# First convolution of a two-layer graph network: scaling moved from VectorE to ScalarE, bias and input added on GpSimd

## The chip, the cores and the metric

The kernel runs on one core of a Trainium2 chip. The metric is the device time of one execution in microseconds (us); less is better. Engines: TensorE (PE in the profile, its weight loads PEld), VectorE (DVE), ScalarE (ACT), GpSimd (POOL) and SyncE (SP), which here only issues transfers.

## The reference, cut to what matters

128 graphs of 128 nodes with 128 features each pass through four blocks, each with a residual: a graph convolution, a gated mixture of four experts whose gate is a graph attention over 524288 edges, a second convolution, and a slice-and-scan block. The change touches the first line alone:

```python
def gnn(x, adj, weight, bias):
    d_inv_sqrt = (sum(adj, axis=-1) + 1e-05) ** (-0.5)
    adj_norm = d_inv_sqrt[..., :, None] * adj * d_inv_sqrt[..., None, :]
    support = einsum('bni,io->bno', x, weight)
    return einsum('bnm,bmo->bno', adj_norm, support) + bias

x = x + gnn(layernorm(x), adj, L0_gnn_weight, L0_gnn_bias)
```

So, of one graph: the mixed sums are scaled row by row by `d_inv_sqrt`, then the bias (a row of 128 numbers, the same for all nodes) and the block's input x are added. The result is x1, on which the gate's projections and the experts' hidden layers are computed.

## The kernel before, in words

The program is a row of stages. The first (`first_stage`, line 187 on) does two jobs at once. VectorE sorts the 524288 edges of the attention: a bitonic network of `min` and `max` instructions over `buf_a`, `buf_b` and `src` (`order` L671 and L672, `order_blocks` L678 and L679). From the thirteenth phase on, TensorE also transposes blocks of 512 columns (`turn`, L385) into the PSUM tiles `sort_bank`, and ScalarE copies them back (L471, L543, L551, L564 and more), each time while VectorE is at the other half. Around the sort, the same engines compute the first convolution, the table of node features and all experts' outputs, in units of four graphs (QUAD = 4, so 32 units).

That second job is cut into periods of 16 beats by hand. There are PERIODS = 34 periods; in period p the convolution runs on unit p (`new`), the gate's rows and the experts' hidden layer on unit p - 1 (`past`), the experts' outputs on unit p - 2 (`old`). Each engine has its own function `beat(i)`, and `due(n)` says how many beats have to be issued by the time that step n of the sort is issued (a step is one `min` or `max`; some three of them every two beats). The order on each engine is therefore fixed; the engines meet through semaphores only. The beats that matter:

- VectorE, beat 0: `bn_stats` of the new unit's x (L594), row sums of adj (L596), then a wait for `x_done` of the past unit and `bn_stats` of its result (L600), and the inputs of a square root (L606, L607). Beat 2: reciprocal of the roots (L610), scale and offset (L613 to L615). Beat 8: the lines that the change takes away (L617 to L625). Between the beats: the sort.
- ScalarE, beat 1: the square root (L482), with a load of its table before it. Beat 2: adjT out of PSUM (L487). Beat 3: `xs` of the new and `xn` of the past unit (L474), four instructions of 128x128 each. Beat 5: yT (L509). Beat 6: xnT (L513). Beat 8: the node rows (L519, L522). Beats 8 to 15: eight Gelu (L528), the first with a load of its table. The experts' outputs (L504) in beats 1, 3, 4, 5.
- TensorE, beat 4: the mixed sums into `mix_ps` (L417), after `x_done` of the unit before. Beat 6: times the weight, again into `mix_ps` (L431). Beat 7: gate's projections (L437). Beats 8 to 15: the hidden layer (L443). The experts' outputs (L393, L396) in beats 0, 2, 3, 4.
- SyncE: the loads of x and adj (L328, L331), one period ahead of their use; the stores of the experts' outputs, of adjT, of the result `xo` after `x_done` (L353) and of the node rows (L357).
- GpSimd: an iota at the start, then a wait until the sort is done, and three stores of the sorted edges (L372, L374).

After the stage come the window, attention, gate and lead stages, and the slice stage from 2990 us to the end, in which GpSimd runs two kinds of `tensor_tensor` of 128x512 (L1905, L1911).

Of the kernel before, what the change touches and what calls it, by code (L numbers as in the profile page):

```python
# [5 lines left out]
ALU = mybir.AluOpType  # L6
ACT = mybir.ActivationFunctionType
# [8 lines left out]
P = 128  # L16
QUAD = 4
# [175 lines left out]
def first_stage(nc, ident, t, x_out, node_rows, table, sorted_edges, shares, adj_turned, starts, chunk_block, base,  # L193
# [16 lines left out]
    units = graphs // QUAD  # L210
# [8 lines left out]
    with ExitStack() as ctx:  # L219
# [5 lines left out]
        with ExitStack() as nctx:  # L225
# [12 lines left out]
            osem = lambda n: nctx.enter_context(nc.semaphore(f"one_{n}"))  # L238
            turn_ps = pb("turn_ps", [P, QUAD, P])
            mix_ps = pb("mix_ps", [P, QUAD, P])  # L240
# [3 lines left out]
            bias_b = os("bias_b", [P, P])  # L244
# [9 lines left out]
            x_sb = os("x", [P, 2, QUAD, P])  # L254
            adj_sb = os("adj", [P, 2, QUAD, P])
            xo = os("xo", [P, 2, QUAD, P])
# [5 lines left out]
            inv = os("inv", [P, 3 * QUAD])  # L262
            scale = os("scale", [P, 2 * QUAD])
# [4 lines left out]
            act_out = os("act_out", [P, QUAD, P])  # L268
# [4 lines left out]
            weights_loaded, folded, b1_in_psum, b1_ready = (osem(n) for n in (  # L273
                "weights_loaded", "folded", "b1_in_psum", "b1_ready"))
# [3 lines left out]
            shares_stored = [osem(f"shares_stored{k}") for k in range(2)]  # L278
            table_stored = osem("table_stored")
            adjT_stored = osem("adjT_stored")  # L280
            (root_asked, root_ready, scaled, xs_ready, adjT_in_psum, adjT_ready, yT_in_psum, yT_ready, out_in_psum,
             x_done, xn_ready, xnT_in_psum, xnT_ready, rows_in_psum, rows_ready, hid_in_psum, hid_ready,
             share_in_psum, share_ready) = (osem(n) for n in (
# [15 lines left out]
            def wait_for(eng, s, n):  # L299
                if n > 0:  # L300
                    eng.wait_ge(s, n)
# [12 lines left out]
            with nc.Block() as block:  # L314
# [50 lines left out]
                @block.gpsimd  # L365
                def _(pool):
                    nc.gpsimd.iota(side_i[:, :], pattern=[[0, 1]], base=0, channel_multiplier=1).then_inc(side_ready, 1)
                    out = sorted_edges[0:n_edges].rearrange("(r q c) k -> q r (c k)", q=P, c=P)
                    for h in range(2):
                        pool.wait_ge(split, 2 * (h + 1))  # L370
                        rows = slice(h * 16, (h + 1) * 16)
                        pool.dma_start(out[:, rows], pairs[:, h * HALF_COLS:(h + 1) * HALF_COLS].rearrange(  # L372
                            "q (r c) k -> q r (c k)", c=P)).then_inc(stored, 16)
                    pool.dma_start(sorted_edges[n_edges:n_edges + CHUNK].rearrange("(p t) k -> p t k", t=TILES),  # L374
                                 pad[:, :, :]).then_inc(stored, 16)
# [93 lines left out]
                def _(act):  # L469
# [7 lines left out]
                    def beat(i):  # L477
                        period, b = divmod(i, BEATS)
                        new, past, old = (unit_at(period, lag) for lag in range(3))
                        if b == 1 and (new is not None or past is not None):  # L480
                            act.wait_ge(root_asked, period + 1)
                            nc.scalar.activation(root[:, :], root_in[:, :], ACT.Sqrt).then_inc(root_ready, 1)  # L482
                        if new is not None and b == 2:
                            act.wait_ge(adjT_in_psum, new + 1)
                            wait_for(act, yT_in_psum, new)
                            wait_for(act, adjT_stored, 16 * new)
                            nc.scalar.copy(adjT[:, :, :], turn_ps[:, :, :]).then_inc(adjT_ready, 1)  # L487
                        if b == 3 and (new is not None or past is not None):
                            act.wait_ge(scaled, period + 1)
                            if new is not None:  # L490
                                for j in range(QUAD):
                                    last = scaled_copy(xs[:, j], x_sb[:, new % 2, j], 0, j)
                                last.then_inc(xs_ready, 1)
                            if past is not None:
                                wait_for(act, xnT_in_psum, past)
                                for j in range(QUAD):
                                    last = scaled_copy(xn[:, j], xo[:, past % 2, j], QUAD, j)
                                last.then_inc(xn_ready, 1)
                        if old is not None and b in (1, 3, 4, 5):
                            j = (1, 3, 4, 5).index(b)  # L500
                            act.wait_ge(share_in_psum, old * QUAD + j + 1)
                            if j == 0:
                                wait_for(act, shares_stored[old % 2], 16 * (old // 2))
                            nc.scalar.copy(share[:, old % 2, j], share_ps[:, j % 2].rearrange("p e f -> p (e f)")).then_inc(  # L504
                                share_ready, 1)
                        if new is not None and b == 5:
                            act.wait_ge(yT_in_psum, new + 1)
                            wait_for(act, out_in_psum, new)
                            nc.scalar.copy(yT[:, :, :], mix_ps[:, :, :]).then_inc(yT_ready, 1)  # L509
                        if past is not None and b == 6:  # L510
                            act.wait_ge(xnT_in_psum, past + 1)
                            wait_for(act, hid_in_psum, past * HB)
                            nc.scalar.copy(xnT[:, :, :], turn_ps[:, :, :]).then_inc(xnT_ready, 1)  # L513
                        if past is not None and b == 8:
                            act.wait_ge(rows_in_psum, past + 1)
                            rows = node_rows[:, past * QUAD:(past + 1) * QUAD, :]
                            got = turn_ps[:, :, :].rearrange("p j c -> p (j c)")[:, 0:QUAD * PROJ].rearrange(
                                "p (j c) -> p j c", j=QUAD)
                            nc.scalar.copy(  # L519
                                rows[:, :, 0:FEATS].rearrange("p j (h c) -> p j h c", h=HEADS)[:, :, :, 0:EXPERTS],  # L520
                                got[:, :, 0:HE].rearrange("p j (h c) -> p j h c", h=HEADS))
                            nc.scalar.copy(rows[:, :, FEATS:NODE_ROW], got[:, :, HE:PROJ]).then_inc(rows_ready, 1)  # L522
                        if past is not None and b >= BEATS - HB:
                            k = b - (BEATS - HB)
                            act.wait_ge(hid_in_psum, past * HB + k + 1)
                            if k == 0:
                                wait_for(act, share_in_psum, past * QUAD)
                            nc.scalar.activation(hid[:, k], hid_ps[:, k % 2], ACT.Gelu,  # L528
                                                 bias=b1_sb[:, k:k + 1]).then_inc(hid_ready, 1)
# [47 lines left out]
                def _(dve):  # L577
# [7 lines left out]
                    def beat(i):  # L585
# [22 lines left out]
                        elif b == 2:  # L608
                            dve.wait_ge(root_ready, period + 1)
                            around.link(nc.vector.reciprocal(inv[:, :], root[:, :]))  # L610
                            wait_for(dve, xs_ready, min(period, units))
                            wait_for(dve, xn_ready, period - 1)
                            tt(scale[:, 0:QUAD], inv[:, 0:QUAD], inv[:, 2 * QUAD:], ALU.mult)  # L613
                            around.link(nc.vector.tensor_copy(scale[:, QUAD:], inv[:, QUAD:2 * QUAD]))
                            stt(out=offset[:, :], in0=moments[:, :, 0], scalar=-1.0, in1=scale[:, :], op0=ALU.mult,  # L615
                                op1=ALU.mult).then_inc(scaled, 1)
                        elif b == 8 and new is not None:  # L617
                            dve.wait_ge(out_in_psum, new + 1)
                            for j in range(QUAD):
                                last = stt(out=act_out[:, j], in0=mix_ps[:, j], scalar=inv[:, 2 * QUAD + j:2 * QUAD + j + 1],  # L620
                                           in1=bias_b[:, :], op0=ALU.mult, op1=ALU.add)
                            around.link(last)
                            wait_for(dve, x_stored[new % 2], 16 * (new // 2))
                            wait_for(dve, xn_ready, new - 1)
                            tt(xo[:, new % 2], act_out[:, :, :], x_sb[:, new % 2], ALU.add).then_inc(x_done, 1)  # L625

                    beats = Beats(beat)
                    key, spare = buf
# [1984 lines left out]
```

## Time and profile before

| what | value |
|---|---|
| time, median of 3 runs | 4893.28 us (4890.43 to 4896.97) |
| the profiled execution's own time | 4907.66 us |
| its span | 4906.0 us |
| busy, share of the span | PE 65%, PEld 51%, DVE 81%, ACT 35%, POOL 27% |
| granted TensorE clock, mean | 0.78 |

The span is the profiled execution from its first instruction to its last; its own time is what the device reports of the same execution. The page cuts the span into 40 slices of 122.65 us each; the first stage fills nine and a half of them. A group of instructions shows its busy time (overlaps counted once), the mean of one, and the idle time of the engine in front of them with what ended it.

### The profile page before, as it was taken

To read this page: it belongs to the slowest core of one execution; us is meant where nothing else is said; L and a number is where in the kernel's file an instruction comes from. 1 tells how busy PE (TensorE), PEld (TensorE's weight loads), DVE (VectorE), ACT (ScalarE), POOL (GpSimd) and SP (SyncE) were. 2 spreads that over 40 slices of the span, in tenths; PEclk is the share of its full clock that TensorE was granted. 3 is DMA by queue.
4 is the path that set the end of the run, shared out by engine and by line. 5 is a ranking of instruction groups with operands and counts; after the bars stand their busy time and mean duration, and the time that the engine had idled before them with its cause. 6 is when DMAs were issued, how large, how long until landed. Compare 5 with 4: busy or idle time off the path is not lost. (4 is left out here: it accounts for less than half of the span.)

```text
span 4906.0 us, 75859 instructions
## 1 busy us (share of the span) xinstructions
PE 3166.3 (65%) x24126; PEld 2494.3 (51%) x24126; DVE 3967.4 (81%) x10161; ACT 1710.3 (35%) x3160; POOL 1344.6 (27%) x1430
## 2 busy tenths in 40 slices
PE   4888888885122222222222215999999999999998
PEld 3555555553122222222222104777777777777777
DVE  8899999988677777777777764888888888888875
ACT  2444555453011111111111103454444544544444
POOL 0000000000477777777777300111111111111111
PEclk9777999887555555555555557999999999999999
DMA  2121112121011111111111021111111111111100
GB/s 88 58 66 64 60 53 71 53 66 65 11 12 11 11 11 11 11 11 11 11 11 11 7 75 60 44 44 44 47 50 49 46 45 44 44 50 44 33 14 10
DMA packets 279297, 187.52 MB, mean 38 GB/s; under 512 B 85957, under 2 KB 238945, under 8 KB 278778
## 3 DMA queue, kind: packets, MB, share of 16 engines
q1 hardware_dynamic: 235770, 148.38, 10.3%
q0 software_dynamic: 43264, 35.74, 4.4%
q8 instruction: 152, 2.49, 0.2%
q14 instruction: 111, 0.91, 0.1%
HBM read 111.11 MB, written 72.89 MB: 38 GB/s over the span
## 5 line engine op out<-in xcount | busy, mean ns | idle before, releaser
L1040 POOL DMA_INDIRECT att_rows<-table,att_edges x1152 | 1090.4, 947 | 398.0 <-issue 351.3
L1076 PE MATMUL att_sums_ps<-att_msg_parts,att_hot 128*128 128x60 bf16 x1152 | 80.8, 234 | 864.2 <-DVE att_msg_parts L1226 864.2
L1076 PEld LDWEIGHTS att_sums_ps<-att_msg_parts,att_hot 128*128 128x128 bf16 x1152 | 61.6, 125 | 875.8 <-DVE att_msg_parts L1226 875.8
L396 PEld LDWEIGHTS one_share_ps<-one_w,one_hid 128*128 128x128 f32 x2048 | 309.8, 239 | 115.8 <-issue 115.8
L396 PE MATMUL one_share_ps<-one_w,one_hid 128*128 128x128 f32 x2048 | 340.1, 334 | 0.0
L1165 DVE TENSOR_TENSOR att_hot<-att_const_ps,att_near_f 128x2304 bf16<-128x2304 f32 x129 | 329.9, 2558 | 4.4
L372 POOL DMA_DIRECT2D sorted_edges<-sort_pairs x2 | 2.7, 1370 | 1205.7 <-DVE sort_pairs L740 1205.7
L1088 ACT COPY att_hotT<-att_hotT_ps 128x640 bf16<-128x640 bf16 (+1 forms) x258 | 152.2, 642 | 492.5 <-PE att_hotT_ps L1050 492.5
L443 PE MATMUL one_hid_ps<-one_xnT,one_w 128*128 128x512 f32 x512 | 255.1, 629 | 15.8 <-ACT one_hid L528 15.8
L2031 PE MATMUL hy_bank<-hy_uT,hy_in_wT 128*128 128x256 f32 x1024 | 235.3, 383 | 0.0
L2103 PE MATMUL hy_bank<-hy_yg,hy_mix_w 128*128 128x256 f32 x1024 | 234.2, 382 | 1.1 <-DVE hy_yg L2478 1.1
L393 PE MATMUL one_share_ps<-one_b_row,one_ones_row 1*128 1x512 f32 x256 | 167.6, 738 | 104.0 <-ACT one_share L504 76.1
L2023 PE MATMUL hy_bank<-hy_uT,hy_in_wT 128*128 128x256 f32 x1024 | 227.5, 380 | 0.0
L1905 POOL TENSOR_TENSOR hy_steps_of<-hy_either,hy_decay_of 128x512 f32<-128x512 f32 x128 | 129.2, 1037 | 312.2 <-DVE hy_decay_of L2410 312.2
L2103 PEld LDWEIGHTS hy_bank<-hy_yg,hy_mix_w 128*128 128x128 f32 x1024 | 192.0, 190 | 39.2 <-issue 14.8
L1918 POOL DMA_DIRECT2D x<-hy_g_xo x28 | 22.3, 797 | 689.3 <-DVE hy_g_xo L2513 689.3
L2023 PEld LDWEIGHTS hy_bank<-hy_uT,hy_in_wT 128*128 128x128 f32 x1024 | 195.8, 191 | 27.0
L2031 PEld LDWEIGHTS hy_bank<-hy_uT,hy_in_wT 128*128 128x128 f32 x1024 | 194.7, 193 | 25.8
L528 ACT ACTIVATE one_hid<-one_hid_ps,one_b 128x512 f32<-128x512 f32 x256 | 172.9, 687 | 64.2 <-PE one_hid_ps L443 63.9
L1098 ACT ACTIVATE att_weight<-att_w_arg 128x36 f32<-128x36 f32 x128 | 29.8, 233 | 468.9 <-DVE att_w_arg L1205 468.9
L1070 PE MATMUL att_near_ps<-att_near_parts,att_hotT 128*128 128x16 bf16 x1152 | 52.0, 176 | 209.8 <-DVEq L1190 209.8
L1173 DVE TENSOR_TENSOR att_above<-att_rows,att_const_ps 128x576 bf16<-128x576 f32 x128 | 96.6, 754 | 104.1 <-issue 91.0
(474 smaller groups left out, 8783.7 us busy)
## 6 DMA issues: line engine op xcount, KB each, us to landing
shares<-one_share SPq DMA_DIRECT2D x32, 1024.0 KB, 4.2
hy_share<-shares SPq DMA_DIRECT2D x112, 256.0 KB, 2.7
att_rows<-table,att_edges POOLq DMA_INDIRECT x1152, 2.4
one_x<-in_x SPq DMA_DIRECT2D x32, 256.0 KB, 3.3
one_adj<-in_adj SPq DMA_DIRECT2D x32, 256.0 KB, 3.5
adj_turned<-one_adjT SPq DMA_DIRECT2D x32, 256.0 KB, 4.5
x<-one_xo SPq DMA_DIRECT2D x32, 256.0 KB, 2.4
hy_x<-x SPq DMA_DIRECT2D x32, 256.0 KB, 3.2
```

What stands on the lines that cost most here:

```text
L393: nc.tensor.matmul(share_ps[:, j % 2].rearrange("p e f -> p (e f)"), ones_row[:, :], b2_row[:, :], start=True, stop=False, skip_group_chec ...
L396: last = nc.tensor.matmul(share_ps[:, j % 2, k // HID], hid[:, k, j * P:(j + 1) * P], w2_sb[:, k // HID, k % HID], start=False, stop=(k % ...
L443: nc.tensor.matmul(hid_ps[:, k % 2], w1_sb[:, k // HID, (k % HID) * P:(k % HID + 1) * P], xnT[:, :, :], start=True, stop=True).then_inc(hi ...
L528: nc.scalar.activation(hid[:, k], hid_ps[:, k % 2], ACT.Gelu, bias=b1_sb[:, k:k + 1]).then_inc(hid_ready, 1)
L1040: nc.gpsimd.indirect_dma_start(out=rows[:, u, t, :], out_offset=None, in_=table, in_offset=bass.IndirectOffsetOnAxis(ap=edges[:, u, 0, t, ...
L1076: last = nc.tensor.matmul(sums_of(u % 2), hot[:, u % 2, t], msg_parts[:, u % 2, t], start=(t == 0), stop=(t == TILES - 1))
L1088: nc.scalar.copy(hotT[:, slot, a:b], hotT_ps[:, k, 0:b - a]).then_inc(hotT_ready, 1)
L1165: tt(hot[:, slot], iota_c.unsqueeze(1).to_broadcast([P, 2 * TILES, P]), near_f[:, slot].rearrange("p k t -> p (k t)").unsqueeze(2).to_broa ...
L1905: last = nc.gpsimd.tensor_tensor(steps_of[:, 2 * pr + b], either[:, :].unsqueeze(1).to_broadcast([P, H, G]), decay_of[:, pr, b].unsqueeze( ...
L2023: last = mm(block_of(1, c), in_wT[:, k, D + c * P:D + (c + 1) * P], uT[:, k, :], start=(k == 0), stop=(k == C - 1))
L2031: last = mm(block_of(4, c), in_wT[:, k, c * P:(c + 1) * P], uT[:, k, :], start=(k == 0), stop=(k == C - 1))
L2103: last = mm(block_of(1, m), mix_w[:, k, m * P:(m + 1) * P], yg[:, k, :], start=(k == 0), stop=(k == C - 1))
```

## The change

In beat 8 VectorE no longer does the four `scalar_tensor_tensor` out of `mix_ps` (scale, add bias, into `act_out`) and the `tensor_tensor` that adds x. ScalarE scales the four blocks out of `mix_ps` into `act_out` in its beat 9, between the first and the second Gelu. GpSimd gets a loop over the 32 units with two `tensor_tensor` of 128x512 each: x plus bias into `xo` as soon as x is loaded and the slot of `xo` is free, and `act_out` plus `xo` into `xo` once ScalarE has scaled; the second signals `x_done`. Two semaphores are new.

```diff
@@ -278,6 +278,7 @@
+            x_biased, out_scaled = osem("x_biased"), osem("out_scaled")
@@ -365,6 +366,17 @@ (GpSimd)
                     nc.gpsimd.iota(side_i[:, :], pattern=[[0, 1]], base=0, channel_multiplier=1).then_inc(side_ready, 1)
+                    pool.wait_ge(weights_loaded, N_WEIGHTS)
+                    for u in range(units):
+                        pool.wait_ge(x_loaded[u % 2], 16 * (u // 2 + 1))
+                        wait_for(pool, x_stored[u % 2], 16 * (u // 2))
+                        wait_for(pool, xn_ready, u - 1)
+                        nc.gpsimd.tensor_tensor(xo[:, u % 2], x_sb[:, u % 2],
+                                                bias_b[:, :].unsqueeze(1).to_broadcast([P, QUAD, P]), ALU.add).then_inc(
+                                                    x_biased, 1)
+                        pool.wait_ge(x_biased, u + 1)
+                        pool.wait_ge(out_scaled, u + 1)
+                        nc.gpsimd.tensor_tensor(xo[:, u % 2], act_out[:, :, :], xo[:, u % 2], ALU.add).then_inc(x_done, 1)
@@ -511,6 +523,13 @@ (ScalarE, beat)
+                        if new is not None and b == 9:
+                            act.wait_ge(out_in_psum, new + 1)
+                            wait_for(act, x_done, new)
+                            for j in range(QUAD):
+                                last = nc.scalar.activation(act_out[:, j], mix_ps[:, j], ACT.Copy,
+                                                            scale=inv[:, 2 * QUAD + j:2 * QUAD + j + 1])
+                            last.then_inc(out_scaled, 1)
@@ -614,15 +633,6 @@ (VectorE, beat)
-                        elif b == 8 and new is not None:
-                            dve.wait_ge(out_in_psum, new + 1)
-                            for j in range(QUAD):
-                                last = stt(out=act_out[:, j], in0=mix_ps[:, j], scalar=inv[:, 2 * QUAD + j:2 * QUAD + j + 1],
-                                           in1=bias_b[:, :], op0=ALU.mult, op1=ALU.add)
-                            around.link(last)
-                            wait_for(dve, x_stored[new % 2], 16 * (new // 2))
-                            wait_for(dve, xn_ready, new - 1)
-                            tt(xo[:, new % 2], act_out[:, :, :], x_sb[:, new % 2], ALU.add).then_inc(x_done, 1)
```

## Rows read from the trace of the kernel before

**Rows 1.** The page's 40 slices of the span: VectorE and GpSimd, busy tenths.

```profile
DVE  8899999988677777777777764888888888888875
POOL 0000000000477777777777300111111111111111
```

**Rows 2.** Stretch of the beats: start:end, length, busy us (instructions), then PEclk, DMA share, GB/s.

```profile
27.00:1165.00 1138.00, 934.58 (x4177) 618.47 (x4177) 1034.25 (x1642) 541.56 (x1022) 0.00 (x0) 0.86 0.18 58
```

**Rows 3.** Waits in the first stage: who <- whom: us in total, times, longest.

```profile
ACT one_root L482 <- DVE one_root_in L607: 164.9, 29, 10.1
...
DVE one_act_out L620 <- PE one_mix_ps L431: 80.7, 28, 8.5
...
DVE sort_buf_a L671 <- ACT sort_src L543: 4.6, 1, 4.6
...
DVE one_inv L610 <- ACT one_root L482: 2.8, 5, 1.6
```

**Rows 4.** The group of the four scalings in the first stage.

```profile
L620 DVE SCALAR_TENSOR_TENSOR one_act_out<-one_mix_ps,one_inv,one_bias_b 128x128 f32<-128x128 f32 x128 | 36.1, 346 | 80.7 <-PE one_mix_ps L431 80.7
```

**Rows 5.** Timeline of one ordinary unit: start us, us, engine line op.

```profile
630.11 1.13 DVE L620 SCALAR_TENSOR_TENSOR one_act_out<-one_mix_ps,one_inv,one_bias_b 128x128 f32<-128x128 f32 x4 [0.15 <-PE one_mix_ps L431]
...
631.27 0.69 DVE L625 TENSOR_TENSOR one_xo<-one_act_out,one_x 128x512 f32<-128x512 f32 x1
...
631.88 1.22 DVE L671 TENSOR_TENSOR sort_src<-sort_buf_a 128x1024 f32<-128x1024 f32 x1
...
632.52 1.26 ACT L528 ACTIVATE one_hid<-one_hid_ps,one_b 128x512 f32<-128x512 f32 x2
...
647.37 0.87 DVE L600 BATCH_NORM_STATS2 one_stats<-one_xo 128x6 f32<-128x128 f32 x4
```

**Rows 6.** Timeline of the first unit, whose beat 8 and next beat 0 adjoin.

```profile
56.81 1.13 DVE L620 SCALAR_TENSOR_TENSOR one_act_out<-one_mix_ps,one_inv,one_bias_b 128x128 f32<-128x128 f32 x4 [6.60 <-PE one_mix_ps L431]
...
59.94 0.87 DVE L600 BATCH_NORM_STATS2 one_stats<-one_xo 128x6 f32<-128x128 f32 x4
```

**Rows 7.** The group of ScalarE's scalings with two per-row operands, first stage.

```profile
L474 ACT ACTIVATE one_xs<-one_x,one_offset,one_scale 128x128 f32<-128x128 f32 x128 | 52.7, 484 | 68.6 <-DVE one_offset L615 68.6
```

**Rows 8.** Timeline around the longest wait of VectorE at L620.

```profile
738.92 1.13 DVE L620 SCALAR_TENSOR_TENSOR one_act_out<-one_mix_ps,one_inv,one_bias_b 128x128 f32<-128x128 f32 x4 [8.51 <-PE one_mix_ps L431]
...
748.58 1.07 ACT L551 COPY sort_src<-sort_bank 128x512 f32<-128x512 f32 x2 [2.75 <-PE sort_bank L385]
...
753.87 1.28 ACT L482 ACT_TABLE_LOAD   x1
...
760.17 0.22 DVE L610 RECIPROCAL one_inv<-one_root 128x12 f32<-128x12 f32 x1
```

**Rows 9.** A GpSimd addition's nearest kin: groups of GpSimd, slice stage.

```profile
L1911 POOL TENSOR_TENSOR hy_skip_part<-hy_same,hy_skip 128x512 f32<-128x512 f32 x64 | 65.3, 1042 | 244.1 <-DVE hy_skip L2458 244.1
```

**Rows 10.** Timeline near the end: two-input VectorE instructions beside and after GpSimd's.

```profile
4875.65 2.04 POOL L1911 TENSOR_TENSOR hy_skip_part<-hy_same,hy_skip 128x512 f32<-128x512 f32 x2 [8.19 <-DVE hy_skip L2458]
4876.73 2.12 DVE L2464 TENSOR_TENSOR hy_scan_f<-hy_scan_f,hy_skip_part 128x512 f32<-128x512 f32 x2 [1.16 <-POOL hy_skip_part L1911]
4878.88 1.29 DVE L2468 TENSOR_TENSOR hy_scanT<-hy_scan_f,hy_kept_part 128x512 f32<-128x512 f32 x2
```

**Rows 11.** Four VectorE instructions of L2329, without and with GpSimd beside them.

```profile
2997.35 1.11 DVE L2329 TENSOR_SCALAR hy_xn<-hy_x,hy_mean,hy_inv 128x127 f32<-128x127 f32 x4
...
4000.02 2.04 POOL L1911 TENSOR_TENSOR hy_skip_part<-hy_same,hy_skip 128x512 f32<-128x512 f32 x2 [7.55 <-DVE hy_skip L2458]
4000.08 2.58 DVE L2329 TENSOR_SCALAR hy_xn<-hy_x,hy_mean,hy_inv 128x127 f32<-128x127 f32 x4
```

**Rows 12.** GpSimd's other addition, and VectorE's L2430 beside it (ns min/median/max).

```profile
3988.44 4.04 POOL L1905 TENSOR_TENSOR hy_steps_of<-hy_either,hy_decay_of 128x512 f32<-128x512 f32 x4 [9.47 <-DVE hy_decay_of L2410]
...
L2430 DVE SCALAR_TENSOR_TENSOR hy_conv<-hy_bank,hy_conv_x,hy_conv x256: 465/474/482, 3040.8 to 4869.9; 128x252 f32<-128x252 f32 x64, 128x248 f32<-128x248 f32 x64
```

## The prediction

> **What bounds the kernel now.** I read the 40 slices first [rows 1]: VectorE is busy 8 to 9 tenths in the first nine slices, GpSimd not at all. The stretch of the beats alone [rows 2] says the same in us: of 1138, VectorE works 1034, ScalarE 542, GpSimd nothing. VectorE carries the sort, and every us that it loses or gains here is one of the stage's, as nothing of the next stage can start before the sort ends. Then the waits [rows 3]. Of VectorE's 104 us of idleness 80.7 stand in front of one line, the first scaling of beat 8, in 28 of 32 units: the sort queues there behind a result that TensorE has not ready. Against that, VectorE waits only 2.8 us for the square root and 4.6 once for a transposed block. The other direction shows the slack of the chain that VectorE feeds: ScalarE, done with its period, waits 164.9 us in 29 places for the next square root's inputs, 5.7 us each. So the first stage is bound by VectorE's queue, its own work and one misplaced wait in it.
>
> **The change part by part.**
>
> *Work taken off VectorE.* In an ordinary unit the four scalings start at 630.11, the addition at 631.27, and the next step of the sort at 631.88 [rows 5]: 1.77 us from start to start. The 128 scalings together keep VectorE busy for 36.1 us [rows 4], 1.13 a unit, as there. It counts for 31 units: 31 x 1.77 = 54.9 us. The first unit is another case: its beat 0 of the next period comes straight behind beat 8 and needs x_done, so that VectorE stands there until the result is made, whoever makes it. Now the scaling starts at 56.81 and the result is read at 59.94 [rows 6]; with 1.65 us on ScalarE and 1.04 on GpSimd it would be there at 59.5, and handing over twice takes some tenths. Nothing gained, nothing lost.
>
> *The wait taken off VectorE.* 80.7 less the first unit's 6.6 [rows 3, 6] is 74.1 us. What is late next is x_done, read by VectorE at beat 0 (L600), and the square root at beat 2. In the ordinary unit ScalarE's first two Gelu run from 632.52 for 1.26 us [rows 5], so the first ends near 633.2; the scaling comes behind it and ends at 634.9; GpSimd's addition needs 1.04 more and may have to wait for one step of the sort, 1.22: x_done at 637.2. VectorE reads the result at 647.37 [rows 5], some 2 us earlier in the new kernel: 8 us are left.
>
> *Work put on ScalarE.* Four instructions of 128x128 with one per-row operand. The nearest row has four with two such operands, 52.7 us for 128, 1.65 a unit [rows 7]; I take that, its upper bound, and as lower bound 1.13, what VectorE needs for the same block. It delays the Gelu behind it, TensorE's hidden layer with them, and ends in the 5.7 us of slack ahead of the next square root. A period gets shorter by about 2 us on average, so some 2 us of it remain: hidden, but with less cover. Where the removed wait was long, the cover is too small. Take the longest [rows 8]: VectorE would be at its beat 2 at 760.17 - 8.51 - 1.77 + 1.66 (two locks, below) = 751.55. ScalarE loads the root's table at 753.87, until 755.15. It would lose a wait of 2.75 for a block of the sort, which comes earlier, and gain 1.65 of scaling and 0.2 of root: ready at 754.25. So 2.7 of the 8.5 us come back as a wait for the root. I take three such places, 8 us. The bounds: nothing, and half of the 74.1, 37 us, if the chain through ScalarE and TensorE sets the pace in every second period.
>
> *Work put on GpSimd.* 64 additions of 128x512 with both inputs in SBUF; the same form takes 1.042 us [rows 9]. GpSimd is idle in this stage, and its three stores behind the loop wait for the end of the sort. By itself this costs nothing. But the trace shows that such an addition and VectorE disturb each other [rows 10]. VectorE's first two-input addition of L2464 starts at 4876.73, when the second of GpSimd's has just begun (4875.65 + 2.04 is its end, 4877.69). The pair takes 2.12 us where the same pair without GpSimd (L2468) takes 1.29: 0.83 lost, for one GpSimd addition. The four instructions of L2329 take 1.11 us alone and 2.58 beside two GpSimd additions [rows 11]: 1.47 lost, 0.73 each. And L2430, one of whose two inputs is in PSUM, stays at 465 to 482 ns in 256 instances, though GpSimd's L1905 runs in just these stretches [rows 12]. So what blocks is a VectorE instruction that reads SBUF twice, and each step of the sort is one. In the sort there is always one running or queued. I charge 0.83 for each addition, the row whose VectorE instruction is of the sort's kind, in 31 units: 62 x 0.83 = 51.5 us. The bounds are 0, should GpSimd find its time beside the instructions with one input (statistics, reductions), and its whole 1.042, 64.6 us.
>
> The Trainium skill has a rule that speaks against the change, in "SBUF — State Buffer", section "Who interferes with whom": VectorE with two SBUF inputs and a GpSimd instruction that reads SBUF take the shared port by an exclusive lock, and the second fully blocks for the first's whole length. By that rule each addition costs its whole 1.042 us, and the time comes to 4837, 13 us above mine. That it blocks at all, the trace agrees with: 0.83 us lost [rows 10].
>
> *The queues.* SyncE waits for x_done before it stores the result, the node rows, and loads x and adj, two units ahead. x_done comes some 6 us later, and these loads are read a period, 33 us, later. Nothing. ScalarE's new wait for TensorE's product ends before it is reached, as ScalarE copied node rows of a later product of TensorE before. PE's clock, 0.86 granted in the stretch [rows 2], I leave as it is.
>
> **The sum.** -54.9 (work) - 74.1 (wait) + 8 (wait that returns) + 51.5 (blocking) = -69.5 us. The profiled execution's own 4907.66 would be 4838.2. It stands 14.4 above the median of the runs, 4893.28; the gain is no share of the span but a sum of pieces, so I subtract it from the median: **4823.8 us**, 1.4% faster. Of that, work moved off VectorE and blocking nearly cancel; the gain is the wait.
>
> **The rivals.**
>
> *GpSimd takes its time in the gaps.* If VectorE, whose next instruction is always queued, keeps the port and GpSimd gets it beside one-input instructions, the 51.5 us are not paid: 4893.3 - 121 = 4772. For it: beat 0 has several us of statistics, some ahead of the wait for x_done. Against: in both meetings of rows 10 and 11 GpSimd's additions kept their 1.02 us and VectorE paid.
>
> *The wait comes back whole.* Once VectorE runs ahead, ScalarE and TensorE pace the stage: the 74.1 us stand in front of the square root or x_done instead. -54.9 + 51.5 = -3.4: 4890, no change that can be told. For it: ScalarE gets 1.65 us more a period, and only 5.7 were free. Against: 164.9 us of slack stand against 54.9 + 74.1 - 51.5 = 77.5 of speed-up and 52.7 of new work, and VectorE's root wait has a further step or two of the sort, 2 to 4 us, ahead of it.
>
> *The blocking costs more than the wait.* The change turns out slower where one addition costs VectorE more than (54.9 + 74.1 - 8) / 62 = 1.95 us. It would where the two engines alternate within an instruction and both stretch, which no row shows with VectorE's queue full; at 2.5 us, 62 x 2.5 = 155 and the time is 4893.3 - 121 + 155 = 4927. For it: in rows 10 and 11 GpSimd starts beside an idle or a one-input VectorE, never behind a queue of two-input instructions. Against: GpSimd's 64 additions of L1911 average 1.042 us [rows 9] with VectorE beside them, and VectorE's second instruction of L2464 took its ordinary time again once GpSimd had ended.
>
> **How the numbers follow.** The forecast (0.56) has bounds of its own: blocking of 0.73 to 1.042 us, 45.3 to 64.6 in all, and 0 to 37 us of returned wait give 4810 to 4866. GpSimd in the gaps 0.23; wait comes back whole 0.12; blocking above 1.95 us 0.09. The range that leaves out the last two, or most of them, is 4770 to 4868. A change under 0.2%, 10 us, is about what a measurement of this kernel cannot tell from none. Faster takes the first two and a part of the third, 0.83; same 0.09; slower 0.08.
>
> **What would show it.** In the changed kernel's stretch of the beats: GpSimd busy some 66 us in 64 additions (1.04 each, more if it is the one that waits); steps of the sort of 1.22 us with a tail of instances near 2.1 to 2.3, about 60 of them; no VectorE wait at mix_ps, but some 8 us at the root (L610) and the 6 to 8 us of the first unit at x_done; ScalarE's wait for the root's inputs down from 165 to under 60 us; the window stage starting 70 us earlier and everything behind unchanged. The forecast is wrong if the sort's instructions keep 1.22 throughout, if VectorE's waits for ScalarE or x_done exceed 45 us, or if GpSimd's additions grow beyond 2 us.

## The result and the profile after

| | before | changed |
|---|---|---|
| median | 4892.34 us, 4 runs (4890.43 to 4896.97) | 4821.44 us, 4 runs (4817.61 to 4848.33) |
| the profiled execution's own time and span | 4907.66, 4906.0 | 4848.33, 4846.6 |

The ratio is 0.9862, with a 95% interval of 0.983 to 0.9894: 1.4% faster, 71 us. The forecast was 4823.8.

First the page of the changed kernel, the same slices as in [rows 1]:

```profile
DVE  8999999996677777777777746888888888888875
POOL 1321111100777777777777000111111111111111
```

VectorE is now full from the second slice on and ends the stage 79 us, some two thirds of a slice, sooner; GpSimd has work beside it. Then the stretch up to the start of the last step of this stage, before (1205 us) and changed (1126 us), columns as in [rows 2]:

```profile
0.00:1205.00 1205.00, 959.24 (x4289) 633.75 (x4289) 1093.40 (x1689) 554.48 (x1043) 1.20 (x9) 0.86 0.20 62
```

```profile
0.00:1126.00 1126.00, 956.57 (x4289) 610.38 (x4289) 1077.72 (x1529) 583.85 (x1171) 169.01 (x73) 0.82 0.21 66
```

VectorE was idle for 1205.0 - 1093.4 = 111.6 us and is for 48.3. Its busy time fell by 15.7 only, although 160 of its instructions are gone: the rest of their time has come back inside the sort's instructions, as the timeline below shows. GpSimd is busy for 169 us where two additions in 32 units at 1.04 would be 67. The waits of the changed kernel, which correspond to [rows 3]:

```profile
ACT one_root L494 <- DVE one_root_in L626: 92.2, 27, 8.0
...
DVE one_inv L629 <- ACT one_root L494: 10.5, 7, 3.9
...
DVE one_stats L619 <- POOL one_xo L379: 7.8, 1, 7.8
```

Nothing is left of the 80.7 us at the scaling; 10.5 us stand at the square root and 7.8 in the first unit at x_done. GpSimd's two additions and ScalarE's scaling, groups of the first stage:

```profile
L379 POOL TENSOR_TENSOR one_xo<-one_act_out,one_xo 128x512 f32<-128x512 f32 x32 | 107.0, 3345 | 872.2 <-ACT one_act_out L530 872.2
L374 POOL TENSOR_TENSOR one_xo<-one_x,one_bias_b 128x512 f32<-128x512 f32 x32 | 61.9, 1935 | 21.9 <-DMA one_b_row<-in_L_ffn_b 21.9
...
L530 ACT ACTIVATE one_act_out<-one_mix_ps,one_inv 128x128 f32<-128x128 f32 x128 | 36.5, 374 | 2.2 <-PE one_mix_ps L443 2.2
```

An addition should take about as long each time, yet they average 3.3 and 1.9 us. The timeline shows two ways in which they meet the sort, whose ordinary step (one `min` or `max` of 128x1024) lasts 1.22 us. In its later phases (start us, us, engine line op):

```profile
617.45 1.23 DVE L681 TENSOR_TENSOR sort_src<-sort_buf_a 128x1024 f32<-128x1024 f32 x1
618.13 1.66 POOL L379 TENSOR_TENSOR one_xo<-one_act_out,one_xo 128x512 f32<-128x512 f32 x1 [30.21 <-ACT one_act_out L530]
618.59 2.29 DVE L682 TENSOR_TENSOR sort_src<-sort_buf_a 128x1024 f32<-128x1024 f32 x1
619.76 2.25 POOL L374 TENSOR_TENSOR one_xo<-one_x,one_bias_b 128x512 f32<-128x512 f32 x1
620.80 2.29 DVE L681 TENSOR_TENSOR sort_src<-sort_buf_a 128x1024 f32<-128x1024 f32 x1
```

The addition waits for the running step, then two steps in a row last 2.29 us instead of 1.22, one for each addition. In the early phases:

```profile
168.69 1.22 DVE L688 TENSOR_TENSOR sort_buf_a<-sort_buf_b 128x1024 f32<-128x1024 f32 x1
168.83 7.88 POOL L379 TENSOR_TENSOR one_xo<-one_act_out,one_xo 128x512 f32<-128x512 f32 x1 [21.85 <-ACT one_act_out L530]
169.82 1.22 DVE L689 TENSOR_TENSOR sort_buf_a<-sort_buf_b 128x1024 f32<-128x1024 f32 x1
...
175.50 0.86 DVE L613 BATCH_NORM_STATS2 one_stats<-one_x 128x6 f32<-128x128 f32 x4
```

Here the steps follow each other every 1.13 or 1.14 us at their full speed, and the addition lasts until VectorE turns to its statistics. Counted through the whole timeline: 11 additions of more than 3 us, eight of them, of 6.6 to 9.3 us, held until the statistics; and 37 ordinary steps of the sort stretched by 0.95 to 1.1 us, to which comes one of the four steps of 128x2048 (3.36 us instead of 2.29). That makes 38. Four ordinary steps that last 2.0 us in the kernel before too are not counted.

### The profile page after: what moved, and what is told of

Its sections match the earlier page's. It is cut to its first block and busy times, and to the rows that moved or that the text cites. A ratio compares the mean times of both kernels' runs of the same rounds, so it can differ in the third digit from the quotient of the medians.

```text
span 4846.6 us, 75959 instructions
## 1 busy us (share of the span) xinstructions
PE 3235.3 (67%) x24126; PEld 2501.2 (52%) x24126; DVE 3946.7 (81%) x10001; ACT 1742.1 (36%) x3288; POOL 1512.1 (31%) x1494
## 5 line engine op out<-in xcount | busy, mean ns | idle before, releaser
L379 POOL TENSOR_TENSOR one_xo<-one_act_out,one_xo 128x512 f32<-128x512 f32 x32 | 107.0, 3345 | 872.2 <-ACT one_act_out L530 872.2
L408 PEld LDWEIGHTS one_share_ps<-one_w,one_hid 128*128 128x128 f32 x2048 | 295.3, 229 | 115.6 <-issue 115.6
L408 PE MATMUL one_share_ps<-one_w,one_hid 128*128 128x128 f32 x2048 | 323.1, 321 | 0.0
L455 PE MATMUL one_hid_ps<-one_xnT,one_w 128*128 128x512 f32 x512 | 281.5, 688 | 18.3 <-ACT one_hid L547 18.3
L2041 PE MATMUL hy_bank<-hy_uT,hy_in_wT 128*128 128x256 f32 x1024 | 252.3, 404 | 0.0
L2113 PE MATMUL hy_bank<-hy_yg,hy_mix_w 128*128 128x256 f32 x1024 | 247.4, 398 | 1.1 <-DVE hy_yg L2488 1.1
L2033 PE MATMUL hy_bank<-hy_uT,hy_in_wT 128*128 128x256 f32 x1024 | 239.9, 396 | 0.0
L2041 PEld LDWEIGHTS hy_bank<-hy_uT,hy_in_wT 128*128 128x128 f32 x1024 | 202.6, 201 | 34.6
L2033 PEld LDWEIGHTS hy_bank<-hy_uT,hy_in_wT 128*128 128x128 f32 x1024 | 199.7, 195 | 35.6
L547 ACT ACTIVATE one_hid<-one_hid_ps,one_b 128x512 f32<-128x512 f32 x256 | 173.8, 695 | 66.7 <-PE one_hid_ps L455 66.3
```

The lines of the kernel that those rows point to most:

```text
L408: last = nc.tensor.matmul(share_ps[:, j % 2, k // HID], hid[:, k, j * P:(j + 1) * P], w2_sb[:, k // HID, k % HID], start=False, stop=(k % ...
L455: nc.tensor.matmul(hid_ps[:, k % 2], w1_sb[:, k // HID, (k % HID) * P:(k % HID + 1) * P], xnT[:, :, :], start=True, stop=True).then_inc(hi ...
L2033: last = mm(block_of(1, c), in_wT[:, k, D + c * P:D + (c + 1) * P], uT[:, k, :], start=(k == 0), stop=(k == C - 1))
L2041: last = mm(block_of(4, c), in_wT[:, k, c * P:(c + 1) * P], uT[:, k, :], start=(k == 0), stop=(k == C - 1))
L2113: last = mm(block_of(1, m), mix_w[:, k, m * P:(m + 1) * P], yg[:, k, :], start=(k == 0), stop=(k == C - 1))
```

## The experiments

Each ran beside the kernel before on the same chip; a ratio is to that. "Sort ends" is the start of the first splitting instruction behind the sort, of the profiled execution: 1204.6 us before, 1125.2 in the changed kernel.

**e1: no additions at all.** GpSimd's loop is taken out and ScalarE writes `xo` itself; bias and input are left out.

```diff
-                                last = nc.scalar.activation(act_out[:, j], mix_ps[:, j], ACT.Copy,
+                                last = nc.scalar.activation(xo[:, new % 2, j], mix_ps[:, j], ACT.Copy,
...
-                            last.then_inc(out_scaled, 1)
+                            last.then_inc(x_done, 1)
```

> The changed kernel without GpSimd's loop: ScalarE scales straight into xo and signals x_done, bias and input are left out. Theory A (GpSimd's additions block VectorE, 42 us in all): the sort's steps all take 1.22 us again, the sort ends near 1083 us of the span instead of 1125, and the time is some 42 us under the changed kernel's 4821, 4779. Rival B (the stretched steps come from something else that the change brought, as ScalarE's scaling): steps of 2.2 us stay, 4815 to 4825.

Measured 4788.25 us, ratio 0.9774 (0.9757 to 0.979); sort ends at 1083.0. No step is stretched:

```profile
0.00:1084.00 1084.00, 885.59 (x4289) 573.67 (x4289) 1037.89 (x1529) 582.95 (x1171) 1.20 (x9) 0.93 0.22 69
```

With the same instructions on VectorE as in the changed kernel it is busy for 1037.9 us instead of 1077.7: GpSimd's additions cost VectorE 39.8 us. That is 1.05 us for each of the 38 steps. Rival B falls, as ScalarE's scaling is still there. The sort ends where expected, but the median is 9 us above the 4779 expected: of the 42 us gained at the end of the sort 33 arrive in the runs, and where the others went is not shown.

**e2: one addition a unit**, `act_out` plus x; the bias is left out.

> The changed kernel with one GpSimd addition a unit, act_out plus x; the bias is left out. Theory A: the second additions, which found VectorE in the sort in 21 of 32 units, were some 21 of 45 blockings at 1.05 us: 22 us less, 4799, sort ends near 1103. Rival B (blocking goes by time in which GpSimd is free to start, so that one addition is as bad as two): no change against 4821.

4801.27 us, ratio 0.9796 (0.978 to 0.9813); sort ends at 1102.8, 21 ordinary steps stretched and one of 128x2048. By the end of the sort one addition costs 19.8 us over e1, two cost 42.2. The cost goes by the addition, and the rival falls.

**e3: only the beat is moved.** The kernel before, one number changed.

```diff
-                        elif b == 8 and new is not None:
+                        elif b == 12 and new is not None:
```

> The kernel before with one number changed: VectorE does its scaling and adding in beat 12 instead of beat 8. Theory C (the gain of the change is the wait in beat 8, work taken off and blocking nearly cancel): the wait at L620 falls from 80.7 to 7 to 15 us, of it 6.6 in the first unit, and the time is 4820 to 4828, as the changed kernel's. Rival D (the work taken off VectorE is the gain, or VectorE's wait only moves to the square root): 4870 to 4892.

4831.91 us beside 4898.2, ratio 0.9862 (0.9846 to 0.9879), the ratio of the change itself; sort ends at 1129.6. Its wait:

```profile
DVE one_act_out L620 <- PE one_mix_ps L431: 7.4, 2, 6.6
```

Of 80.7 us, 6.6 of the first unit and 0.8 are left, and no work was moved to another engine. The median is 4 us above the range expected, but before is at 4898.2 in these runs and not at 4892, and the gain, 66.3 us, is the expected one. Rival D falls.

**e4: ScalarE scales, VectorE adds, late.** Two additions of 128x512 in VectorE's beat 14 in place of GpSimd's loop.

```diff
+                        elif b == 14 and new is not None:
+                            dve.wait_ge(out_scaled, new + 1)
+                            around.link(tt(act_out[:, :, :], act_out[:, :, :],
+                                           bias_b[:, :].unsqueeze(1).to_broadcast([P, QUAD, P]), ALU.add))
...
+                            tt(xo[:, new % 2], act_out[:, :, :], x_sb[:, new % 2], ALU.add).then_inc(x_done, 1)
```

> ScalarE scales in beat 9 as in the change, but VectorE adds bias and input in its beat 14, two additions of 128x512; GpSimd does nothing. VectorE spends 2 x 0.61 us a unit, 39 us in all, with no blocking. Theory A and C together: 42 us of blocking gone, 39 us of additions back, and no wait beyond the first unit's: 4818 to 4824, level with the changed kernel. Rival (blocking costs more than the trace of the changed kernel shows, or the late beat brings waits at the square root back): under 4805, or over 4840.

4823.45 us, ratio 0.9851 (0.9833 to 0.9869); sort ends at 1121.5. VectorE is busy for some 39 us more than in e1, by its own additions; blocking cost it 39.8 in the changed kernel, and 46.9 in that kernel's second trace (e11). So the additions cost the stage about as much on GpSimd, by blocking, as on VectorE itself.

**e5: additions under the statistics, first try.** One wait more, on a signal that VectorE's sequencer gives at the start of beat 0.

```diff
+                        pool.wait_ge(begun, u + 1)
...
+                            if past is not None:
+                                dve.sem_inc(begun, 1)
```

> The changed kernel with one more wait: GpSimd's second addition starts only when VectorE begins its beat 0 of the next period, where it has some 1.4 us of one-input statistics ahead of the wait for x_done and 1.5 us behind it; the bias addition of the next unit follows. Theory A (only two-input VectorE instructions are blocked, and only while an addition runs): no more than 3 steps of the sort above 1.4 us, 42 us of blocking gone, a wait of 0 to 0.5 us a unit for x_done in its place: 4780 to 4797, faster than the change by 25 to 42 us. Rival (an addition costs VectorE its time wherever it is put, or the late x_done holds up the chain of ScalarE and TensorE): 4815 or more.

4805.12 us, ratio 0.9825 (0.9789 to 0.9861), sort ends at 1117.2: above the 4780 to 4797 expected and below the rival's 4815. 26 steps are still stretched, and the timeline shows why:

```profile
626.52 1.23 DVE L684 TENSOR_TENSOR sort_src<-sort_buf_a 128x1024 f32<-128x1024 f32 x1
626.73 2.14 POOL L380 TENSOR_TENSOR one_xo<-one_act_out,one_xo 128x512 f32<-128x512 f32 x1 [28.66 <-DVEq L612]
627.66 2.29 DVE L685 TENSOR_TENSOR sort_src<-sort_buf_a 128x1024 f32<-128x1024 f32 x1
628.84 2.25 POOL L374 TENSOR_TENSOR one_xo<-one_x,one_bias_b 128x512 f32<-128x512 f32 x1
629.88 0.86 DVE L616 BATCH_NORM_STATS2 one_stats<-one_x 128x6 f32<-128x128 f32 x4
```

The signal comes from the sequencer (DVEq) at 626.7, with the rest of one step of the sort and the whole of another still ahead of the statistics at 629.9.

**e6: a sort with gaps.** The early phases wait for the instruction just ahead, as the later ones do.

```diff
-                                if b < k - 1:
-                                    dve.wait_ge(stepped, n - 2)
-                                elif n:
-                                    dve.wait_ge(stepped, n - 2 * down)
+                                if n:
+                                    dve.wait_ge(stepped, n)
```

> The changed kernel with the early sort phases waiting for the instruction just ahead, as the later phases do, in place of the one before that. The trace of the change has GpSimd's additions stretched to 7 to 9 us there, 11 of them, without cost to VectorE. Theory E (GpSimd gets the port only where VectorE's queue runs empty for a moment, so a queue with no gap keeps it out): with gaps no addition lasts over 3.5 us, the early phases lose 14 us by the gaps and 15 to 23 us by 15 to 22 more blockings, in all 4845 to 4860. Rival F (the early phases' access patterns or addresses keep GpSimd out): additions of 7 to 9 us stay, 4830 to 4838 by the gaps alone.

4846.87 us, ratio 0.9899 (0.9883 to 0.9916), sort ends at 1157.0, 56 steps stretched instead of 38. Its additions, ns min/median/max:

```profile
L374 POOL TENSOR_TENSOR one_xo<-one_x,one_bias_b x32: 1263/2248/2623, 25.0 to 1055.8; 128x512 f32<-128x512 f32 x32
L379 POOL TENSOR_TENSOR one_xo<-one_act_out,one_xo x32: 1260/1713/2318, 58.8 to 1094.9; 128x512 f32<-128x512 f32 x32
```

None is kept out any more, in the same phases and with the same addresses: rival F falls, and the waits between VectorE's steps are what lets GpSimd in. But theory E is shown only in part. The added wait stands in front of each pair of `min` and `max`; between the two there is none. Yet additions get in there as well:

```profile
142.19 1.23 DVE L688 TENSOR_TENSOR sort_buf_a<-sort_buf_b 128x1024 f32<-128x1024 f32 x1
142.65 1.88 POOL L379 TENSOR_TENSOR one_xo<-one_act_out,one_xo 128x512 f32<-128x512 f32 x1 [28.99 <-ACT one_act_out L530]
143.33 2.29 DVE L689 TENSOR_TENSOR sort_buf_a<-sort_buf_b 128x1024 f32<-128x1024 f32 x1
```

L689 starts 1.14 us after L688, as closely as in the phases that kept GpSimd out, and is blocked. So are 30 of the 56 stretched steps here, and all 26 of e5. And in the early phases of the changed kernel two additions got in without such a wait, at 74 and 259 us. What decides in the single case is not shown.

**e7 and e8: what of GpSimd's work blocks.** e1 with two memsets, or two copies, of 128x512 a unit.

> e1_no_adds with two GpSimd memsets of 128x512 a unit, into a tile that nothing reads, after x_done; bias and input are left out as there. Theory G (what is shared is the way SBUF is read): memsets read nothing, the sort's steps keep 1.22 us, the time is that of e1_no_adds, ratio 0.977 to 0.978. Rival H (any GpSimd instruction on SBUF blocks VectorE): 45 or more steps of the sort stretched by a memset's length, ratio 0.980 or more.

> e7_memsets with two GpSimd copies of 128x512 in their place, one input in SBUF; bias and input are left out as there. Theory G: a copy reads, so it blocks for its own length, which is shorter than an addition's 1.26 us: 40 to 50 steps of the sort stretched by 0.5 to 0.9 us, 20 to 40 us over e1_no_adds. Rival (only an instruction with two inputs blocks): none stretched, the time of e1_no_adds.

Memsets: 4781.45 us, ratio 0.9769 (0.9745 to 0.9792); sort ends at 1082.7, no step stretched, though memsets start in the middle of steps:

```profile
598.93 1.23 DVE L675 TENSOR_TENSOR sort_src<-sort_buf_a 128x1024 f32<-128x1024 f32 x1
599.43 1.11 POOL L373 MEMSET one_act_out<- 128x512 f32 x2 [31.67 <-ACT one_xo L524]
600.07 1.22 DVE L676 TENSOR_TENSOR sort_src<-sort_buf_a 128x1024 f32<-128x1024 f32 x1
```

Copies: 4798.9 us, ratio 0.9803 (0.9784 to 0.9821); sort ends at 1100.9, 33 ordinary steps of 1.5 to 1.7 us and two of 128x2048 stretched as well. Of these GpSimd instructions it is those that read SBUF that block: rival H falls with e7, the rival of the two inputs with e8. A copy alone takes 0.61 us and costs a step about 0.4, 0.2 less than its length, as an addition of 1.26 costs 1.05: fewer and smaller than I expected. Of the 18 us, VectorE's busy time is 13.4; the rest are waits.

**e9: additions under the statistics, second try.** The signal is now the end of the first statistics instruction.

```diff
+                        pool.wait_ge(begun, u + 2)
...
+                                nc.vector.bn_stats(stats[:, 0, 0], x_sb[:, new % 2, 0]).then_inc(begun, 1)
```

> As e5_timed_adds, but GpSimd is let go by the end of the first statistics instruction of beat 0 instead of by a signal of VectorE's sequencer, which the trace of e5 shows some 3 us ahead of VectorE's own beat 0. Theory A: no step of the sort above 1.4 us from the additions, a wait of 0.2 to 0.5 us a unit for x_done (the addition of 1.26 starts 0.4 us into 1.4 us of statistics), 7 to 15 us in all; sort ends near 1092 against 1125 of the change; 4786 to 4798. Rival (what e5 did not gain is the late x_done, not the early signal): sort ends near 1115, 4805 to 4815.

4799.53 us, ratio 0.98 (0.9782 to 0.9817), below the changed kernel's on the same chip, 0.9844 (0.9828 to 0.986). Sort ends at 1093.2, one step stretched, as expected; the median is 1.5 us above the range. A unit:

```profile
647.93 0.66 DVE L615 BATCH_NORM_STATS2 one_stats<-one_x 128x6 f32<-128x128 f32 x3
648.19 1.27 POOL L380 TENSOR_TENSOR one_xo<-one_act_out,one_xo 128x512 f32<-128x512 f32 x1 [27.59 <-DVE one_stats L613]
648.51 0.67 DVE L617 TENSOR_REDUCE one_deg<-one_adj 128x4 f32<-128x512 f32 x1
649.42 1.26 POOL L374 TENSOR_TENSOR one_xo<-one_x,one_bias_b 128x512 f32<-128x512 f32 x1
649.49 0.87 DVE L623 BATCH_NORM_STATS2 one_stats<-one_xo 128x6 f32<-128x128 f32 x4 [0.31 <-POOL one_xo L380]
```

Both additions run beside statistics and a reduction, and neither side stretches. Not every instruction with one input is as safe: L2329 in [rows 11] reads one tensor and two values per row, and four of them took 2.58 us instead of 1.11 beside GpSimd. The price is the wait of 0.31 us at L623: 17.0 us in 31 units, the first unit's 7.8 among them. This kernel leaves nothing of the reference out and is the fastest such kernel of the study, 2.0% faster than before.

**e10, e11, e12: gaps alone, and both kernels again.** e10 is the kernel before with e6's waits.

> The kernel before with e6's tighter waits in the early phases of the sort, no GpSimd additions. It prices the gaps alone: 132 instructions with 0.11 us each in front, 14 us, less what the wait of beat 8 shrinks by, 4 to 7 us: sort ends 7 to 14 us later than before. Theory E wants e6's loss of 32 us against the change to be mostly blocking, so this one well under 32; rival F wants it near 32.

> The changed kernel once more, on the chip of e9. Its profiled execution took 4848 us where the other runs took 4818 to 4824, and its slice stage had a granted clock of 0.93 against 0.99 before. If the clock of that stage made the difference, this one with a clock near 0.99 there ends the sort near 1125 again and takes 4815 to 4825 profiled; if the profiled time is the kernel's own, 4840 or more again.

> The kernel before once more, for a second trace of it. Its first profiled execution took 4907.66 where the runs' median was 4892, and e10, which only adds waits, ended its sort 3.4 us earlier than that trace. If the first trace's stage was long by TensorE's lower clock (0.86 granted in the first 1205 us), which the wait of beat 8 passes on to VectorE, this one with a higher clock there ends its sort near 1190 to 1197 with a wait at L620 of 66 to 73 us, and e10 is 4 to 11 us behind it. If the first trace was typical: 1203 to 1206 and 80 us again.

e10: 4904.98 us, ratio 1.0019 (1.001 to 1.0029), sort ends at 1201.2; that is 8.9 us after e12's 1192.3, against the 32 us by which e6 ends its sort after the first trace of the change (29.5 after e11's). So the gaps alone don't explain e6's loss: its 18 more stretched steps (11 more than e11's) are worth 12 to 19 us of it.

e11: 4822.92 us, sort ends at 1127.5, and 43 ordinary steps and two of 128x2048 are stretched. Its window to the end of the sort, and what returned of the wait:

```profile
0.00:1128.00 1128.00, 909.10 (x4289) 592.90 (x4289) 1084.78 (x1529) 583.06 (x1171) 163.51 (x73) 0.91 0.21 66
```

```profile
DVE sort_src L681 <- ACT sort_buf_a L483: 10.1, 1, 10.1
...
DVE one_inv L629 <- ACT one_root L494: 2.8, 5, 1.6
```

VectorE is busy for 46.9 us more than in e1. The wait at the square root is 2.8 us, that of the kernel before: the 10.5 of the first trace, taken at a granted clock of 0.82 in its first 1126 us, are not here, at 0.91. From 2935 us to the end, most of the slice stage, e11 and the first trace of the change differ by the granted clock, 0.99 against 0.93, and by 24 us of length (windows of the two):

```profile
2935.00:4822.00 1887.00, 1764.96 (x13848) 1470.00 (x13848) 1595.96 (x4280) 913.66 (x1500) 241.08 (x252) 0.99 0.14 40
```

```profile
2935.00:4846.00 1911.00, 1835.79 (x13844) 1500.82 (x13842) 1596.87 (x4279) 916.60 (x1500) 241.15 (x252) 0.93 0.13 39
```

e12 gives a second trace of the kernel before: ratio 0.9997 (0.9986 to 1.0008), the sort ends at 1192.3, and

```profile
DVE one_act_out L620 <- PE one_mix_ps L431: 69.0, 26, 6.6
...
DVE sort_src L671 <- ACT sort_buf_a L471: 4.4, 1, 4.4
```

```profile
0.00:1193.00 1193.00, 933.37 (x4289) 614.34 (x4289) 1093.27 (x1689) 554.33 (x1043) 1.20 (x9) 0.88 0.20 63
```

The trace on which I predicted had some 12 us more of this wait than e12, with a granted clock of 0.86 in its first 1205 us against 0.88 in e12.

## Why the prediction was right, step by step, and where it was not

The time came out as forecast, 2.4 us from the median, and e1 and e3 show its two main pieces, blocking and the wait. That it came so close is in part luck: the wait was put too high, the blocking too high as well, and the two errors work against each other.

- **Work taken off VectorE**: 54.9 forecast. e1, which has no blocking, is busy for 1037.9 us against 1093.4: 55.5. Right.
- **The wait**: 74.1 off and 8 back, 66.1 net, from the first trace, which showed 80.7. Between the first traces of the two kernels VectorE's idle time fell from 111.6 to 48.3, 63.3 us, of the kind forecast: 10.5 at the root (8), 7.8 in the first unit (6 to 8). But e12 showed 69.0 at L620. Between e12 and e11, at granted clocks of 0.88 and 0.91, idle time fell from 99.7 to 43.2, 56.5 us, and nothing came back at the root; one wait for a transposed block grew from 4.4 to 10.1 instead. I took one execution's wait, which depends on TensorE's time, for the kernel's. So here it was the size of the term that missed, by some 10 us, and the place of the returned wait.
- **Blocking**: 62 x 0.83 = 51.5 forecast; 39.8 measured in the first trace of the change and 46.9 in e11. Both factors missed: 38 and 45 stretched steps, not 62, and 1.05 us for each, not 0.83. The step that failed is "In the sort there is always one running or queued", from which I concluded that each addition costs. In the early phases, where steps follow one another without a gap, eight additions were kept out until VectorE came to its statistics, which they do not block; the rival in which GpSimd takes its time beside one-input instructions was true of these. The addition that followed each of the eight fell beside the statistics as well. e6 shows that waits between the steps make the difference there; why a step right behind another is blocked in the later phases and not in the early ones stays open.
- **The price of one blocking** was low because the addition is longer here: 1.26 us, not 1.042. In both cases the loss is 0.21 us less than that length: 0.83 beside 1.042 in [rows 10], 1.05 beside 1.26 here. The Trainium skill, in "SBUF — State Buffer", section "Who interferes with whom", tells of an exclusive lock between a VectorE instruction with two inputs in SBUF and a GpSimd instruction that reads SBUF, not one that only writes it. With that the traces agree: copies blocked and memsets did not (e8, e7). It also says that the second fully blocks; here a blocking cost 1.05 us where the addition took 1.26.
- **What blocks**: I read [rows 11] and [rows 12] as "a VectorE instruction that reads SBUF twice". Rows 11 do not fit this: L2329 reads one tensor there and was stretched. For the sort's steps, which read two, the reading held.
- **ScalarE**: 1.65 us a unit was the upper bound; it is 36.5 for 32, 1.14. Its wait for the root's inputs fell from 164.9 to 92.2 (115.9 in e11), not under 60. Hidden, as forecast.
- **GpSimd**: 1.04 for an addition was read off L1911, which I called an addition and which is a multiplication with two broadcast operands; alone an addition is 1.26 here (e6, e9). Which of the two differences makes it longer is not shown. I had named additions beyond 2 us as a sign against the forecast. They came, 3.3 us on average for L379. What exceeds 1.26 was GpSimd's own waiting and cost VectorE nothing: the sign was badly chosen.
- **The rest unchanged**: the profiled execution of the change was 20 us longer behind the sort than before's, with a granted clock of 0.72 there against 0.75; e11, at 0.76, was not.

The sum between e12 and e11: 56.5 of idle time and 8.5 of busy time (55 taken off, 47 of blocking back) make 65 us earlier at the end of the sort, where 69.5 were forecast; the runs gained 71 to 74. Behind the sort the traces other than the change's first differ by up to 14 us, so the last 6 to 9 us stay unassigned.

The rivals: that the wait comes back whole, and that blocking costs more than the wait, are excluded by the idle time and by e1.

## What to carry to other kernels

Ask first in which place of its queue a moved piece stood: here one number, the beat, was worth as much as moving the work to two other engines (e3). When VectorE is the bound and reads two tensors of SBUF in most of its instructions, an addition on GpSimd is not free: each one that met a step cost VectorE 1.05 us, 0.2 less than its own length (e1). Here that is about what VectorE needs to do the additions itself (e4). It is nearly free beside one-input statistics, where it has to be put by a signal at the end of a VectorE instruction (e9). A wait that ends on another engine should be read off more than one execution before it becomes a term.

## What the hardware showed that I had not expected

- Eight GpSimd additions of 1.26 us were kept from SBUF until they had lasted 6.6 to 9.3 us, by steps that follow one another every 1.14 us. With a wait in front of each pair of steps none lasted more than 2.62 us, though 30 of the steps they blocked started without a gap (e6).
- GpSimd memsets of 0.525 us ran beside two-input VectorE instructions without either being stretched; copies of 0.61 us did not (e7, e8).
- A blocked step lost less than the length of what blocked it, each time by about 0.2 us: 1.05 for an addition of 1.26, 0.4 for a copy of 0.61, 0.83 for the multiplication of 1.04 in [rows 10].
- A signal that VectorE's sequencer gives by itself came 3.1 us ahead of the engine's instruction behind it (e5).
